# A wider look-ahead for PSUM banks in a hand-ordered attention and feed-forward kernel, new planner costs, and a subtraction that changes engine

## The chip, the core and the metric

The kernel runs on one core of a Trainium2 chip. A core has TensorE (matrix products, written to PSUM), VectorE (DVE), ScalarE (ACT), GpSimd (POOL) and SyncE (SP), which run their own instruction streams and meet at semaphores; here SP issues nearly all the DMAs. PSUM holds eight banks of 128 x 512 f32. The metric is the time of one execution in microseconds (us), the median over several.

## The reference

One transformer block with adaptive normalisation, on x of shape (2, 2048, 256), all in float32:

```python
mod = (silu(c) @ wmod).reshape(2, 6, 1, 256)      # sa, ca, ga, sb, cb, gb; |ga|, |gb| at least 0.25
h = layernorm(x) * (1 + ca) + sa
q, k, v = h @ wq.T, h @ wk.T, h @ wv.T            # 16 heads of 16, in 4 groups; 4 heads of keys and values
att = softmax(causal(q @ k.T / 4))                # per batch and head, 2048 x 2048
x = x + ga * ((att @ v) @ wo.T)
h = layernorm(x) * (1 + cb) + sb
out = x + gb * (relu(h @ W1 + b1) @ W2 + b2)      # 256 -> 1024 -> 256
```

## The kernel before

**Tiling.** Each batch of 2048 rows is cut into four chunks of 512 (`CHUNK`), eight chunks `c` in all; `local(c)` is the chunk's place in its batch. The heads are taken in four groups `g` of four (one group shares keys and values). A round is a pair (c, g): 512 queries of four heads against all the 4 x (local(c) + 1) tiles of 128 keys up to the diagonal. So the rounds of chunks 0 and 4 have four key tiles and those of chunks 3 and 7 have sixteen.

**Steps of a round.** `max`: queries (128) times keys (512), written to a bank; DVE reduces each row to its maximum (L978), or, where the causal mask cuts the block, adds the mask and reduces in one instruction (L983) whose full-size output goes to a throw-away buffer `scratch`. `negmax` and `maxrows` turn the round's maxima into two rows that SP copies by DMA below the queries (L786), so that the `scores` product (keys times queries, 128 x 512 for one head) already holds score minus maximum. ACT takes the exponential of each scores bank (L910) into `probs`, POOL zeroes what lies above the diagonal in diagonal tiles (L880), and `values` multiplies the four heads' probabilities with the values, summed over the round in bank 6 (L1141). ACT copies the sum out (L928); `turn` divides by the sum of exponentials on DVE (L1026 to L1037).

**Projections and feed-forward.** While the rounds of chunk c run, the work of its neighbours is mixed in as `fill` steps. In the rounds with g = 0: the normalisation of chunk c + 1 (`ln1`, `xn1`: DVE statistics L1010 to L1020, POOL L834 and L836, ACT L918), its transposes `xT` (L1190), and the output projection `wo` of chunk c - 1. With g = 1: `kv` and `q` of chunk c + 1, and `ln2`, `xn2`, `hT` (transposes) and half of `up` of chunk c - 1. With g = 2: the other half of `up`. With g = 3: `down`. After chunk 7 what is left (`wo`, `ln2`, `hT`, `up`, `down` of chunk 7) runs with no attention beside it.

**High and low parts.** The projections `kv`, `q` and `up` keep float32 precision by three faster products of high and low parts. For each transposed half n = 0, 1 of `xT` or `hT`, ACT writes `hT` from the bank with scale and shift (L950), then its rounded high part `h_parts[0]` (L953), and DVE subtracts to get the low part `h_parts[1]` (L1084); TensorE waits for it (`s_h`) at the head of each k of the product. 32 such subtractions are made. POOL makes similar subtractions for the lowest parts of q and k (L872) and once for W1 (L867).

**The order.** All the engines walk one list of steps, `plan`, so within an engine the order is that of the plan. `make_plan` places the steps, and `fit` then replays them on a cost model of the engines (class `Model`) and takes, of four streams (scores, values, maxima, the rest), the step that could start first, within a window of 16. The model also assigns the banks: seven banks (0 to 5 and 7) are shared by scores, maxima and fills, and each step takes the one that the model expects to be free first. At run time TensorE waits for the previous user of that bank and for nothing else (`wait_bank`). `RING` limits the model's look-ahead:

```python
when = [min(self.free.values())] + (self.exps[-RING:][:1] if len(self.exps) >= RING else [])
```

A `scores` step may start, in the model, once the exponential RING steps back is done; a `max` step likewise with `self.frees`. `RING` is also the number of `scratch` slots; the masked maximum waits on `s_max_free` so that a slot is written again only after its earlier use.

Of the kernel before, what the change touches and what calls it, by code (L numbers as in the profile page):

```python
# [38 lines left out]
F32 = mybir.dt.float32  # L39
F32R = mybir.dt.float32r  # L40
BF16 = mybir.dt.bfloat16
ACT = mybir.ActivationFunctionType
# [21 lines left out]
VW = 32  # L64
RING = 3
DMA = 16
# [11 lines left out]
GATE_STEPS = 4  # L78
PROBS = 3
SCALES = 6  # L80

# [19 lines left out]
def local(c):  # L101

    return c % CHUNKS
# [39 lines left out]
class Model:  # L143
# [103 lines left out]
    def take(self, step):  # L247
# [21 lines left out]
        elif kind == "max":  # L269
            width = max_width(step)  # L270
            busy = width if step[5] < local(step[1]) else width + 80
            self.frees.append(self.on_dve(busy, self.on_pe(0.423 * width, ready)))
# [8 lines left out]
        elif kind == "turn":  # L281
            _, c, g = step
            self.done[("oT", GROUPS * c + g)] = self.on_dve(CHUNK, ready)
            self.on_dve(CHUNK // 2, self.dve + DVE_LATENCY)
            if g % DH:
# [5 lines left out]
        elif kind in ("xn1", "xn2"):  # L291
            done = self.on_act(1.1 * D, ready)
            if step[2] == CT - 1:
# [9 lines left out]
        elif kind == "fill":  # L303
# [15 lines left out]
            if what in ("xT", "hT"):  # L319
                bank = self.on_act(1.1 * CHUNK, done)  # L320
                self.done[("h", what, c, n)] = self.on_dve(CHUNK, self.on_act(CHUNK, self.act))
            elif what in ("q", "kv"):
                if what == "kv":
                    self.done[("vT", c)] = self.on_act(CHUNK, done)
                bank = self.done[("rest", what, c, n)] = self.on_dve(CHUNK, self.on_act(CHUNK, done))
            elif what == "v":
                bank = self.done[("v", c)] = self.on_dve(CHUNK // 2, done)
            elif what == "up":
                bank = self.done[("relu", c, n)] = self.on_act(1.1 * CHUNK, done)
            elif what in ("wo", "down"):  # L330
                bank = self.done[(what, c, n)] = self.on_dve(CHUNK, done)
# [168 lines left out]
def adaln_block(nc, x, w_q, w_kv, w_o, w_up, b_up, w_down, b_down, cond, w_mod, out):  # L500
# [56 lines left out]
    with ExitStack() as ctx:  # L557
# [48 lines left out]
        values = sb("values", [P, SLOTS * CT, GROUPS, VW])  # L606
        scratch = sb("scratch", [P, RING, CHUNK], BF16)
        row_max = sb("row_max", [P, GH, CT, CHUNKS])
# [191 lines left out]
        def _(pool):  # L800
# [27 lines left out]
            for step in plan:  # L828
# [35 lines left out]
                elif step == ("split", "up"):  # L864

                    pool.wait_ge(s_w_hi, 3)
                    nc.gpsimd.tensor_tensor(wup[1][:], wup_raw, wup[0][:].bitcast(F32),  # L867
                                            ALU.subtract).then_inc(s_w, 1)
                elif kind == "middle":
                    n = column(step)  # L870
# [15 lines left out]
        def _(act):  # L886
# [14 lines left out]
            for step in plan:  # L901
# [42 lines left out]
                if what in ("xT", "hT"):  # L944

                    norm, b = ("xT", "hT").index(what), c // CHUNKS
                    if c == 0:
# [3 lines left out]
                                         bias=mod[:, norm, n, b:b + 1]).then_inc(done, 1)  # L951
                    wait_drained(act, what, c, n)
                    nc.scalar.activation(h_parts[0][:, n, :], hT[:, n, :], ACT.Copy).then_inc(s_h_hi, 1)  # L953
                elif what == "q":
# [14 lines left out]
        def _(dve):  # L969
            for step in plan:  # L970
                kind = step[0]
                if kind == "max":
# [6 lines left out]
                    else:  # L979
                        wide = (i + 1) * P  # L980
                        wait_past(dve, s_max_free, n - RING + 1)
                        wait_apart(dve, s_max_ready, maxes.at(step))
                        nc.vector.tensor_tensor_reduce(scratch[:, n % RING, 0:wide], psum[:, bank, 0:wide],  # L983
                                                       causal[:, CHUNK - wide:], 1.0, NEG, ALU.add, ALU.max,
# [96 lines left out]
                elif what in ("xT", "hT"):  # L1081

                    dve.wait_ge(s_h_hi, hs.at(step))
                    nc.vector.tensor_tensor(h_parts[1][:, n, :], hT[:, n, :], h_parts[0][:, n, :].bitcast(F32),  # L1084
                                            ALU.subtract).then_inc(s_h, 1)
                elif what in ("wo", "down"):
# [175 lines left out]
```

## Time and profile before

| | |
|---|---|
| median of 3 runs (lowest to highest) | 1145.49 us (1145.07 to 1146.15) |
| the profiled execution, its own time | 1144.76 us |
| its span in the trace | 1143.0 us |
| busy: PE, DVE, ACT, POOL | 1067.4, 869.3, 758.1, 194.2 us |
| granted TensorE clock, mean | 0.981 of full speed |

PE's busy time is the union of its matmuls from start to modelled end. Consecutive matmuls overlap, so a PE that is called busy may still start its steps later than it could. PEld is the weight load, which runs ahead of its matmul. An "idle before" in brackets is the engine's own idle time, with the instruction that ended it.

### The profile page before, as it was taken

Reading aid. Unit: us, or ns where it says so; the run is one execution under the profiler, and the core shown is the slowest. Engines: PE = TensorE matmul, PEld = TensorE weight load, DVE = VectorE, ACT = ScalarE, POOL = GpSimd, SP = SyncE. Lnnn points to the kernel's source line nnn. Section 1 sums busy time; section 2 is a strip of 40 time slices with the busy share of each in tenths; the row PEclk is TensorE's granted clock in tenths of the full one; section 3 lists DMA queues with packets and bytes.
Section 4 is the critical chain, followed back from the end, with each engine's and each line's share of the span. In section 5 each row is a group of like instructions: output and inputs, shape, how many; then the busy total and the mean of one; then the engine's idle time right before and its main releaser. Section 6 shows DMA issues by size and latency. Waiting matters only on the chain.

```text
span 1143.0 us, 38026 instructions
## 1 busy us (share of the span) xinstructions
PE 1067.4 (93%) x16128; PEld 570.6 (50%) x16128; DVE 869.3 (76%) x2298; ACT 758.1 (66%) x1567; POOL 194.2 (17%) x351
## 2 busy tenths in 40 slices
PE   6588999999999999999989989999999999999978
PEld 5343455644455444545545545564445554444455
DVE  3799978988879999783586867898887999887020
ACT  5356666388774778777775467648877567877941
POOL 4342221112110102101141142111211001010020
PEclk9798999999999999999999999999999999999999
DMA  9600040002200002100123205000220000000000
GB/s 274 96 3 2 5 68 2 22 21 47 26 2 12 30 3 50 23 2 2 40 38 36 77 15 71 3 21 2 49 25 2 12 12 2 2 3 2 2 20 19
DMA packets 32378, 32.77 MB, mean 29 GB/s; under 512 B 4560, under 2 KB 31440, under 8 KB 32208
## 3 DMA queue, kind: packets, MB, share of 16 engines
q1 hardware_dynamic: 31664, 29.81, 13.4%
q8 instruction: 127, 2.08, 0.8%
q10 hardware_dynamic: 544, 0.53, 0.1%
q14 instruction: 43, 0.35, 0.1%
HBM read 10.10 MB, written 4.19 MB: 13 GB/s over the span
## 4 chain that ended last, share of the span: by engine, by line
PE 73%; ACT 13%; DVE 4%; issue 3%; POOL 1%; DMA 1%; SPq 0%; DVEq 0%; POOLq 0%; ACTq 0%
PE psum L1102 45%; PE psum L1141 18%; ACT probs L910 8%; PE psum L1108 4%; PE psum L1109 3%; PE psum L1110 3%; ACT xn L918 2%; DVE row_max L978 2%; ACT hT L950 1%; ACT h_part L953 1%; DVE scratch L983 1%; DMA q_stack<-part 1%; ACT o_sb L928 1%; POOL probs L880 0%; DVE stats L1010 0%
## 5 line engine op out<-in xcount | busy, mean ns | idle before, releaser
L910 ACT ACTIVATE probs<-psum 128x512 f32<-128x512 f32 (+3 forms) x1280 | 597.5, 541 | 259.9 <-PE psum L1102 256.7
L978 DVE TENSOR_REDUCE row_max<-psum 128x1 f32<-128x512 f32 x768 | 499.1, 684 | 42.2 <-PE psum L1102 39.8
L1102 PE MATMUL psum<-k_stack,q_stack 96*32 96x512 bf16 (+3 forms) x5120 | 403.8, 353 | 10.0 <-DVE row_max L983 2.5
L1102 PE MATMUL psum<-q_stack,k_stack 98*32 98x512 bf16 (+3 forms) x5120 | 394.2, 352 | 15.7 <-issue 5.5
L1141 PE MATMUL psum<-probs,values 128*32 128x512 f32 (+3 forms) x2560 | 296.7, 533 | 10.5 <-POOL probs L880 5.3
L983 DVE CUSTOM_DVE_ANT_0 scratch<-psum,causal 128x128 bf16<-128x128 f32 (+3 forms) x512 | 242.1, 483 | 69.7 <-issue 52.8
L1102 PEld LDWEIGHTS psum<-k_stack,q_stack 96*32 96x32 bf16 x5120 | 146.1, 97 | 198.5 <-issue 55.2
L1102 PEld LDWEIGHTS psum<-q_stack,k_stack 98*32 98x32 bf16 x5120 | 150.1, 97 | 172.7 <-ACT probs L910 36.7
L880 POOL TENSOR_SCALAR_AFFINE_SELECT probs<-probs 128x256 f32<-128x256 f32 x256 | 103.9, 408 | 756.5 <-ACT probs L910 754.3
L1102 PE MATMUL psum<-wdown_g,relu 128*32 128x256 f32 x2048 | 131.1, 379 | 0.0
L1141 PEld LDWEIGHTS psum<-probs,values 128*32 128x32 f32 x2560 | 78.7, 111 | 61.0 <-ACT probs L910 11.6
L1102 PEld LDWEIGHTS psum<-wdown_g,relu 128*32 128x32 f32 x2048 | 70.3, 109 | 36.2 <-issue 2.8
L965 ACT ACTIVATE relu<-psum,bup 128x512 f32<-128x512 f32 x64 | 44.0, 687 | 59.3 <-PE psum L1110 59.3
L1108 PE MATMUL psum<-h_part,wup 128*128 128x512 f32 x128 | 56.3, 440 | 7.1 <-ACT probs L910 4.1
L1109 PE MATMUL psum<-h_part,wup 128*128 128x512 f32 x128 | 52.2, 408 | 0.0
L1110 PE MATMUL psum<-h_part,wup 128*128 128x512 f32 x128 | 51.9, 406 | 0.0
L1026 DVE STREAM_TRANSPOSE o_tok<-o_sb 128x512 f32<-128x512 f32 x32 | 22.5, 703 | 36.9 <-ACT o_sb L928 36.9
L1084 DVE TENSOR_TENSOR h_part<-hT,h_part 128x512 fp32r<-128x512 f32 x32 | 22.4, 699 | 36.0 <-ACT h_part L953 35.7
L1091 DVE TENSOR_TENSOR xs<-psum,xs 128x512 f32<-128x512 f32 x32 | 22.1, 689 | 35.2 <-PE psum L1102 35.0
L918 ACT ACTIVATE xn<-xs,shift,rstd 128x256 f32<-128x256 f32 x64 | 33.5, 611 | 13.8 <-POOL shift L836 13.6
L983 DVE DVE_READ_ACCUMULATOR2_ANT row_max<- 128x1 f32 x512 | 42.3, 83 | 0.0
L872 POOL TENSOR_TENSOR part<-rest,part 128x512 bf16<-128x512 f32 x24 | 27.8, 1164 | 65.7 <-ACT part L938 65.7
(85 smaller groups left out, 573.6 us busy)
## 6 DMA issues: line engine op xcount, KB each, us to landing
q_stack<-part SPq DMA_DIRECT2D x96, 128.0 KB, 4.7
xs<-x SPq DMA_DIRECT2D x8, 512.0 KB, 3.8
out<-xs SPq DMA_DIRECT2D x16, 256.0 KB, 2.2
k_stack<-part SPq DMA_DIRECT2D x48, 64.0 KB, 3.0
wdown_g<-w_down SPq DMA_DIRECT2D x2, 1024.0 KB, 10.3
relu<-w_mod SPq DMA_DIRECT2D x1, 1024.0 KB, 7.9
probs<-w_up SPq DMA_DIRECT2D x1, 1024.0 KB, 10.5
relu<-w_mod ACTq DMA_DIRECT2D x1, 512.0 KB, 5.6
```

Source lines behind the costliest of these rows:

```text
L872: nc.gpsimd.tensor_tensor(part[2][:, n, :], rest[:, n, :], part[1][:, n, :], ALU.subtract).then_inc(s_lo, 1)
L880: nc.gpsimd.affine_select(out=p, in_=p, compare_op=ALU.is_ge, fill=0.0, base=0, pattern=[[0, 2], [1, P]], channel_multiplier=-1).then_inc( ...
L910: nc.scalar.activation(probs[:, u % PROBS, h, first:], psum[:, bank_of[step], first:], ACT.Exp, scale=SCALE).then_inc(s_exp, 1)
L918: last = nc.scalar.activation(xn[:, i, :], xs[:, c % CHUNKS, i, :], ACT.Identity, scale=rstd[:, i:i + 1], bias=shift[:, i:i + 1])
L965: nc.scalar.activation(relu[:, n, :], src, ACT.Relu, bias=bup[:, n:n + 1]).then_inc(done, 1)
L978: nc.vector.tensor_reduce(to, psum[:, bank, :], AX_X, ALU.max).then_inc(s_max_free, 1)
L983: nc.vector.tensor_tensor_reduce(scratch[:, n % RING, 0:wide], psum[:, bank, 0:wide], causal[:, CHUNK - wide:], 1.0, NEG, ALU.add, ALU.max ...
L1102: last = nc.tensor.matmul(to[slices(t, VW)], w[:, slices(t, VW)], moving, start=start, stop=stop, skip_group_check=True)
L1108: nc.tensor.matmul(to, w[0], h[0], start=start, stop=False)
L1109: nc.tensor.matmul(to, w[1], h[0], start=False, stop=False)
L1110: return nc.tensor.matmul(to, w[0], h[1], start=False, stop=stop)
L1141: last = nc.tensor.matmul(psum[slices(m, VW), OUT_BANK, first:], values[:, key_tile(c, j), g, :], probs[:, u % PROBS, m, first:], start=(j ...
```

## The change

`RING` goes from 3 to 4, in the model alone. `scratch` gets a size of its own, `SCRATCH = 2` slots, and its wait follows. Several costs in the model change. The ACT copy of the high part comes for both halves after both `hT` writes, and the low part is subtracted by GpSimd, except for the first chunk's `xT`. None of it changes what is computed.

```diff
-RING = 3
+RING = 4
+SCRATCH = 2
         elif kind == "max":
-            busy = width if step[5] < local(step[1]) else width + 80
+            busy = width if step[5] < local(step[1]) else width + 8
         elif kind == "turn":
-            self.done[("oT", GROUPS * c + g)] = self.on_dve(CHUNK, ready)
-            self.on_dve(CHUNK // 2, self.dve + DVE_LATENCY)
+            self.done[("oT", GROUPS * c + g)] = self.on_dve(1.26 * CHUNK, ready)
+            self.on_dve(1.7 * CHUNK // 2, self.dve + DVE_LATENCY)
         elif kind in ("xn1", "xn2"):
-            done = self.on_act(1.1 * D, ready)
+            done = self.on_act(2.06 * D, ready)
             if what in ("xT", "hT"):
-                bank = self.on_act(1.1 * CHUNK, done)
-                self.done[("h", what, c, n)] = self.on_dve(CHUNK, self.on_act(CHUNK, self.act))
+                bank = self.on_act(1.26 * CHUNK, done)
+                if n == DH - 1:
+                    for k in range(DH):
+                        high = self.on_act(1.14 * CHUNK, self.act + 100 - 100 * k)
+                        first = (what, c) == ("xT", 0)
+                        self.done[("h", what, c, k)] = self.on_dve(CHUNK, high) if first else self.on_pool(1160, high)
             elif what == "up":
-                bank = self.done[("relu", c, n)] = self.on_act(1.1 * CHUNK, done)
+                bank = self.done[("relu", c, n)] = self.on_act(1.26 * CHUNK, done)
-        scratch = sb("scratch", [P, RING, CHUNK], BF16)
+        scratch = sb("scratch", [P, SCRATCH, CHUNK], BF16)
         # GpSimd
+                elif ends(step) and step[1] in ("xT", "hT") and step[3] == DH - 1 and step[1:3] != ("xT", 0):
+                    _, what, c, _, _ = step
+                    for k in range(DH):
+                        pool.wait_ge(s_h_hi, hs.at(fill_end(what, c, k)))
+                        nc.gpsimd.tensor_tensor(h_parts[1][:, k, :], hT[:, k, :], h_parts[0][:, k, :].bitcast(F32),
+                                                ALU.subtract).then_inc(s_h, 1)
         # ScalarE
-                    wait_drained(act, what, c, n)
-                    nc.scalar.activation(h_parts[0][:, n, :], hT[:, n, :], ACT.Copy).then_inc(s_h_hi, 1)
+                    if n == DH - 1:
+                        for k in range(DH):
+                            wait_drained(act, what, c, k)
+                            nc.scalar.activation(h_parts[0][:, k, :], hT[:, k, :], ACT.Copy).then_inc(s_h_hi, 1)
         # VectorE
-                        wait_past(dve, s_max_free, n - RING + 1)
+                        wait_past(dve, s_max_free, n - SCRATCH + 1)
-                    dve.wait_ge(s_h_hi, hs.at(step))
-                    nc.vector.tensor_tensor(h_parts[1][:, n, :], hT[:, n, :], h_parts[0][:, n, :].bitcast(F32),
-                                            ALU.subtract).then_inc(s_h, 1)
+                    if c == 0 and what == "xT" and n == DH - 1:
+                        for k in range(DH):
+                            dve.wait_ge(s_h_hi, hs.at(fill_end(what, c, k)))
+                            nc.vector.tensor_tensor(h_parts[1][:, k, :], hT[:, k, :], h_parts[0][:, k, :].bitcast(F32),
+                                                    ALU.subtract).then_inc(s_h, 1)
```

## Rows read from the trace of the kernel before

**Rows 1.** The page: busy time by engine, and the last chain's shares by engine.

```profile
PE 1067.4 (93%) x16128; PEld 570.6 (50%) x16128; DVE 869.3 (76%) x2298; ACT 758.1 (66%) x1567; POOL 194.2 (17%) x351
...
PE 73%; ACT 13%; DVE 4%; issue 3%; POOL 1%; DMA 1%; SPq 0%; DVEq 0%; POOLq 0%; ACTq 0%
```

**Rows 2.** Groups by form: line, operation, shapes, count | busy us, mean ns | idle before.

```profile
L1102 PE MATMUL psum<-k_stack,q_stack 96*32 96x512 bf16 x3584 | 328.5, 384 | 4.4 <-DMA q_stack<-part 1.5 <-DVE rest L1074 1.0 <-ACT probs L910 0.7
...
L1141 PE MATMUL psum<-probs,values 128*32 128x512 f32 x1792 | 235.5, 597 | 6.0 <-ACT probs L910 2.2 <-POOL probs L880 2.0 <-ACT o_sb L928 1.2
...
L1102 PE MATMUL psum<-wdown_g,relu 128*32 128x256 f32 x2048 | 131.1, 379 | 0.0
```

**Rows 3.** Timeline near 469 us, TensorE: start, length, engine, instruction, idle before.

```profile
468.62 0.39 PE L1102 MATMUL psum<-k_stack,q_stack 96*32 96x512 bf16 x4
...
468.84 1.03 PE L1141 MATMUL psum<-probs,values 128*32 128x512 f32 x8
...
469.28 0.11 PEld L1102 LDWEIGHTS psum<-k_stack,q_stack 96*32 96x32 bf16 x4 [0.31 <-DVE row_max L978]
469.70 0.39 PE L1102 MATMUL psum<-k_stack,q_stack 96*32 96x512 bf16 x4
```

**Rows 4.** Windows: stretch, its length, busy time (count) by engine, clock, DMA.

```profile
0.00:53.30 53.30, 30.36 (x217) 22.20 (x219) 28.29 (x98) 22.50 (x37) 20.01 (x29) 0.90 0.87 198
53.30:103.10 49.80, 41.18 (x700) 20.63 (x700) 45.36 (x160) 25.86 (x68) 19.77 (x38) 0.84 0.01 3
...
337.30:383.50 46.20, 46.20 (x836) 26.72 (x832) 43.20 (x96) 23.99 (x50) 3.28 (x9) 1.00 0.03 9
383.50:428.20 44.70, 43.28 (x702) 19.24 (x698) 41.00 (x98) 35.28 (x72) 4.57 (x11) 1.00 0.06 20
428.20:480.70 52.50, 51.87 (x706) 26.05 (x699) 43.64 (x104) 42.02 (x85) 10.77 (x15) 1.00 0.23 40
```

**Rows 5.** Waits over the span: engine, line <- releaser: us in total, times, longest.

```profile
PEld psum L1102 <- ACT probs L910: 76.7, 245, 1.3
...
PEld psum L1102 <- DVE row_max L978: 43.1, 136, 1.0
...
DVE h_part L1084 <- ACT h_part L953: 35.7, 30, 5.8
...
PEld psum L1102 <- DVE row_max L983: 26.3, 73, 2.5
...
PE psum L1190 <- ACT xn L918: 7.0, 7, 2.2
```

**Rows 6.** Timeline near 390 us: ACT's four normalisations and the transposes.

```profile
389.90 2.08 ACT L918 ACTIVATE xn<-xs,shift,rstd 128x256 f32<-128x256 f32 x4
...
392.13 0.63 PE L1190 MATMUL psum<-ident,xn 128*128 128x128 f32 x4 [0.87 <-ACT xn L918]
```

**Rows 7.** Timeline near 455 us, DVE: a masked maximum and the next one.

```profile
454.69 0.55 DVE L983 CUSTOM_DVE_ANT_0 scratch<-psum,causal 128x384 bf16<-128x384 f32 x1
...
455.17 1.98 DVE L978 TENSOR_REDUCE row_max<-psum 128x1 f32<-128x512 f32 x3
```

**Rows 8.** Groups by form: the two kinds of subtraction.

```profile
L1084 DVE TENSOR_TENSOR h_part<-hT,h_part 128x512 fp32r<-128x512 f32 x32 | 22.4, 699 | 36.0 <-ACT h_part L953 35.7
...
L872 POOL TENSOR_TENSOR part<-rest,part 128x512 bf16<-128x512 f32 x24 | 27.8, 1164 | 65.7 <-ACT part L938 65.7
```

**Rows 9.** Timeline of the start, TensorE's first scores.

```profile
53.28 1.47 PE L1102 MATMUL psum<-q_stack,k_stack 98*32 98x512 bf16 x12 [5.55 <-issue]
```

**Rows 10.** Timeline of the last chunk's `hT` and `up`.

```profile
1108.43 2.35 POOL L844 TENSOR_TENSOR xs<-xs,bdown_g 128x1024 f32<-128x1024 f32 x1 [2.19 <-ACT xn L918]
...
1109.16 0.78 ACT L950 ACTIVATE hT<-psum,mod 128x512 f32<-128x512 f32 x1 [0.81 <-PE psum L1190]
...
1111.30 0.63 ACT L953 ACTIVATE h_part<-hT 128x512 fp32r<-128x512 f32 x1
...
1111.43 0.76 PE L1108 MATMUL psum<-h_part,wup 128*128 128x512 f32 x1 [1.87 <-issue]
```

More of the change, by code:

```diff
@@ L980, in _ @@
                         wide = (i + 1) * P
-                        wait_past(dve, s_max_free, n - RING + 1)
+                        wait_past(dve, s_max_free, n - SCRATCH + 1)
                         wait_apart(dve, s_max_ready, maxes.at(step))
-                        nc.vector.tensor_tensor_reduce(scratch[:, n % RING, 0:wide], psum[:, bank, 0:wide],
+                        nc.vector.tensor_tensor_reduce(scratch[:, n % SCRATCH, 0:wide], psum[:, bank, 0:wide],
                                                        causal[:, CHUNK - wide:], 1.0, NEG, ALU.add, ALU.max,
```

## The prediction

> **What bounds the kernel now.** I read the page first. It calls TensorE busy for 93% of the span and gives it 73% of the last chain, ACT 13%, DVE 4% [rows 1]. That busy share can't be taken at its word, because matmuls overlap in it. The reader is to see in the timeline what a step really takes: a 512-column group of four narrow matmuls starts 0.22 us before the next step (468.62 to 468.84), a `values` step 0.86 us (468.84 to 469.70) [rows 3]. With these spacings and the counts of the forms [rows 2] TensorE's whole work is: scores and maxima of full width, 2 x 3584 / 4 = 1792 groups x 0.216 = 387 us; the narrower ones, 768 groups of 256 columns on average, 83; `values`, 1792 / 8 x 0.866 = 194 and 42 for the narrower; `down` 2048 / 16 x 0.866 = 111 and `wo` a quarter of that, 28; 88 fills of six matmuls at 1.38 us (the model's figure, which the timeline keeps within 0.02) 122; transposes and the rest 16. Together 983 us of the 1143 us span. The other 160 us are what any change of order can touch.
>
> Where they lie, by stretch [rows 4]. Up to the first scores 53.3 us hold about 14 us of TensorE work: 39 us lost, most of it loads and a serial start. The four rounds of chunk 0 take 49.8 us for some 30 us of work with DVE busy 45.4: 20 us, bound by DVE. In round (2, 3), at 337.3, nearly nothing is lost (46.2 us for about 46). In round (3, 0), at 383.5, scores, values and the next round's maxima are 12.5 us each, `wo` 3.5 and the transposes 0.9, together 42 against 44.7; round (3, 1), at 428.2, by the same sum with its fills loses 4. So the rounds with g = 0 and 1, which carry normalisation and `hT`, lose 3 to 5 us each where those with g = 3 lose under 1; over the three long chunks of each batch this is 36 + 35 us, and chunk 4 adds 13. What follows the last scores loses the remaining 15 or so.
>
> The waits say for whom [rows 5]. A weight load runs ahead of its matmul, so part of every idle time there is ordinary: the 0.31 us at 469.28 lost nothing, as the matmul behind it still started 0.86 after the one before [rows 3]. I take 0.2 us of each as ordinary (0.1 and 0.3 are the ends). Waits on ACT's exponentials are then 76.7 - 245 x 0.2 = 28 us of true loss (3 to 52), those on DVE's maxima 43.1 + 26.3 - 209 x 0.2 = 28 us (7 to 49). The starts of all steps, read one by one, put 30 on ACT and 27 on DVE, 15 of the latter ahead of chunk 1. With the 7.0 us in which the transposes wait for `xn`, about 35 us hang on ACT, and 12 on DVE from chunk 1 on.
>
> **The change, part by part.**
>
> *DVE loses the low parts.* 30 of 32 subtractions at 699 ns [rows 8] leave it: 21 us. With them goes the wait in front, 35.7 us in 30 times [rows 5], since DVE stood at the head of its queue for ACT's copy while full maxima banks lay behind. So DVE is freed of up to 57 us. It doesn't bound the long rounds (41.0 of 44.7 us busy at 383.5, 43.6 of 52.5 at 428.2 [rows 4]), and so only its share of TensorE's loss can come back: those are the 12 us above, part of them where DVE has just come back from such a pair. The ends are 0 and 12; I take half, -6 us.
>
> *The model's costs.* Today `xn` is costed at 52 + 0.83 x 282 = 286 ns; the trace has four in 2.08 us, about 490 ns each [rows 6]. So the model believes ACT back at the exponentials 0.8 us too early, 16 times, and puts the transposes too early: at 392.13 TensorE stood 0.87 us for them. The new cost is 52 + 0.83 x 527 = 490. The masked maximum was costed as 65 + 1.04 x (384 + 80) = 548 ns; the trace has 0.48 us from the start of one to the next [rows 7], and the new formula gives 473. Both corrections are true to the trace. The full maximum stays at 597 ns against (1.98 - 0.69) / 2, some 0.64 [rows 7], so the model is now optimistic on DVE throughout.
>
> *RING 4.* TensorE's order may run one more scores bank ahead of ACT and one more maximum ahead of DVE. In an ACT burst (four `xn`, 2.08 us; `hT` and its high part, 1.4 us a half) that lets TensorE do a step or two of 0.22 us before it stands. There are about 46 such bursts (16 of `xn`, 14 pairs of `hT`, 16 of `q` and `kv`): at most 46 x 0.44 = 20 us, and nothing where all seven banks are taken. Of the 35 us that hang on ACT I give this and the costs together a third, -12 us; the ends are 0 and -28.
>
> *The low parts on GpSimd.* The nearest row is L872, also 128 x 512 with two SBUF inputs: 1164 ns [rows 8]. A pair takes 2.33 us there against 1.4 on DVE; 30 of them add 35 us to an engine that is busy 194 us [rows 1], so it never bounds. For `xT` the product that needs the low part is 46 or more steps later in today's plan, and the delay is hidden by these. For `hT` `up` follows 7 to 9 steps later; the first half's low part comes about 0.9 us later, the second's 0.7, and today's `up` starts at about that time, for the ACT banks: 0.2 us at seven places, +1.5 us. Masks behind it in GpSimd's queue (L880, for which `values` waits) lie 5 to 8 steps later at five of the `hT`, up to 1 us late: +2 us, between 0 and +5.
>
> The Trainium skill speaks against this part: its page "GPSIMD Engine Reference", section 4.1 Engine selection, puts elementwise work on VectorE and calls GpSimd about 2 times slower for operations with two inputs. The trace's rows have 1164 against 699 ns, a ratio of 1.67 [rows 8]. By the page's factor a pair would take 2.8 us, and the sum would be half a microsecond a pair worse wherever it isn't hidden, 1 or 2 us over the kernel.
>
> *The end.* Nothing covers the last `hT`. Today its low parts are made beside ACT's copies, and `up` starts at 1111.43. After the change the copies would end at about 1110.9 and 1111.45, since the second `hT` write goes first. GpSimd is busy with L844 until 1110.78 [rows 10] and then makes the parts by about 1112.1 and 1113.3: `up` starts 0.7 to 0.8 later and its second half 0.5. +0.7 us.
>
> *The start.* The first scores stand 5.55 us until 53.28 for the negated maxima's DMA [rows 9], which SP issues behind the stack DMAs of chunk 1, and those wait for GpSimd. `kv` of chunk 1 gets its low part 1.1 us later, but DVE can make the gates 3 to 4 us earlier, in place of waiting for ACT's high part (its longest such wait, 5.8 us [rows 5]). The cheaper masked maxima also let the model put two or three more in front of the scores, 0.4 us each of DVE work that chunk 0 lacks today. -1 us, between -3 and +2.
>
> *Scratch with two slots.* The masked maximum now waits for the one but last instead of the last but two. That one ended a whole maximum earlier, and the previous may still run: nothing. If it took away the 0.07 us by which two neighbours overlap [rows 7], 512 of them would cost DVE 36 us, 128 of these in or before chunk 0: up to +9 us on the path.
>
> The sum: -6 - 12 + 1.5 + 2 + 0.7 - 1 = about -15 us, with the caution that some of the first two are the same waits: -13. Against the profiled execution's own 1144.8 us that is 1131.8; the median lies 0.7 higher, so 1132.5 us.
>
> **The rivals.**
>
> *Hardly any of it comes back.* The loss is in chains that a deeper look-ahead doesn't shorten (exponential to `values`, stack DMAs), and -3 us of DVE relief is all: 1142.5 us. For it speaks that TensorE already loses under 1 us in the rounds with g = 3. Against it, that the waits on ACT are many and short [rows 5].
>
> *Too many claims on seven banks* (the other side). Four scores, four maxima and two fills are ten claims where there were eight. The model then gives each step a bank that it thinks only just free, and as it undercosts the exponential (477 ns against 0.51 to 0.54 in a row) and the full maximum (597 against 640), TensorE stands there in earnest. The -12 us then don't come, some -3 remain of the other terms, and if the 56 us of true loss grow by a fifth, 11 us, the kernel comes to 1153.5. It decides, with the -12 missing, from a growth by a twentieth, which is under 0.01 us on each of the 454 waits; with them, from a quarter. For it speaks that the loads of scores and maxima which wait for ACT or DVE wait for banks already today [rows 5]; against it, that the costs come nearer to the trace.
>
> *GpSimd late on the path.* If the pair stands in front of masks or `up` at full length, 2.3 us less the 1.4 of DVE at 14 places, and the masks 1 us at as many, it costs 14 x 0.9 + 14 = 27 us against the 18: 1154.5. The planner knows of this cost (`on_pool(1160)`), which speaks against it.
>
> *The gain is larger.* Half of the 71 us lost in the long chunks comes back with a part of chunk 4: 1108 to 1118 us.
>
> **How the numbers follow.** The forecast has 0.52 (own range 1124 to 1141), hardly any 0.20 (half of it under the 0.2%, which is 2.3 us and about what a measurement of this kernel tells from no change), too many claims 0.16, GpSimd late 0.06, larger gain 0.06. Faster: 0.52 + 0.11 + 0.06 = 0.69; same 0.09 + 0.02 = 0.11; slower 0.14 + 0.06 = 0.20. The range for 8 in 10 leaves out the larger gain beyond 1118 and the upper half of the two slower cases: 1118 to 1149 us.
>
> **What the profile after would show.** DVE's busy time down by 21 us and the wait at its L1084 gone but for the first pair; GpSimd's up by 35. The loads' waits on L910 down by some 12 us or more, the transposes' wait on `xn` near 0 instead of 7.0. The rounds at g = 0 and 1 shorter by 1 to 2 us, those at g = 3 as they were. The start of `up` in the last chunk 0.7 us later after its transposes. I am wrong if the waits on L910 and the maxima grow with the same counts, if masks (L880) appear as TensorE's releasers for long times, or if the model's order moves projections so late that stack DMAs end waits.

## The result, and the profile after

| | median (lowest to highest), 20 runs each | profiled execution | its span |
|---|---|---|---|
| before | 1146.33 us (1143.28 to 1150.55) | 1144.76 us | 1143.0 us |
| after | 1143.81 us (1138.99 to 1147.47) | 1144.71 us | 1143.0 us |

The ratio after to before is 0.9974, with a 95% interval of 0.9963 to 0.9986: the kernel is about 3 us faster, a little more than the measurement can tell from nothing. The forecast was 13 us. The two profiled executions have the same span by chance; that of before lies 1.6 us under its median, that of after 0.9 above. So the profiles show what changed inside the span, and the medians what it came to.

The page after, busy time and the last chain's shares [rows 1]:

```profile
PE 1073.7 (94%) x16128; PEld 569.4 (50%) x16128; DVE 858.7 (75%) x2268; ACT 749.0 (66%) x1567; POOL 232.0 (20%) x381
...
PE 75%; DVE 7%; ACT 6%; issue 5%; POOL 2%; DMA 0%; SPq 0%; DVEq 0%; ACTq 0%; POOLq 0%
```

ACT's share of the chain fell from 13 to 6%, as an added look-ahead ought to make it; DVE's rose from 4 to 7%, although 30 instructions had left DVE. That is the first sign. Stretches after, the rounds of [rows 4] where they now lie, with round (2, 1) and (6, 1) added (length, busy time by engine, granted clock, DMA share):

```profile
0.00:58.50 58.50, 33.53 (x221) 24.11 (x222) 32.15 (x100) 22.05 (x37) 23.68 (x31) 0.85 0.81 181
58.50:106.30 47.80, 40.65 (x700) 19.94 (x702) 43.36 (x155) 25.53 (x68) 19.95 (x38) 0.86 0.01 3
258.50:306.30 47.80, 45.27 (x567) 23.23 (x563) 36.92 (x91) 33.21 (x69) 12.95 (x17) 0.93 0.31 43
339.40:385.20 45.80, 45.80 (x824) 25.28 (x817) 42.71 (x96) 24.15 (x50) 3.27 (x9) 1.00 0.03 9
385.20:429.10 43.90, 43.20 (x704) 19.23 (x699) 40.02 (x96) 34.91 (x74) 7.05 (x13) 1.00 0.06 20
429.10:480.40 51.30, 51.02 (x707) 24.98 (x702) 43.71 (x104) 40.65 (x82) 12.85 (x17) 1.00 0.26 41
801.60:849.20 47.60, 45.07 (x563) 23.18 (x559) 36.84 (x91) 33.18 (x68) 12.94 (x17) 0.93 0.31 43
```

and round (2, 1) before:

```profile
259.20:303.20 44.00, 41.98 (x553) 21.12 (x547) 35.05 (x91) 34.05 (x70) 11.11 (x16) 1.00 0.34 47
```

Chunk 0, (3, 0) and (3, 1) became shorter by 2.0, 0.8 and 1.2 us. But the start is 5.2 us longer, and the rounds (2, 1) and (6, 1) are each some 3.8 us longer, at a granted clock of 0.93 in place of 1.00. Taken from first scores to first scores over the whole span, in us against before: start +5.2, chunk 0 -2.1, rounds with g = 0 of the other chunks -4.6, g = 1 +7.6, g = 2 -9.9, g = 3 +4.1, the last stretch (from the first scores of round (7, 3) to the end) -0.3. Fills moved between the rounds of a chunk, so g = 2 and g = 3 are to be read together; the start and g = 1 are where something was lost.

The timeline of after, inside round (2, 1), shows one such loss. The lines give start, length and engine; a meeting is, from here on, the product `ctx_tok` running at the same time as GpSimd's bias addition to `xs`:

```profile
266.95 2.35 POOL L849 TENSOR_TENSOR xs<-xs,bdown_g 128x1024 f32<-128x1024 f32 x1 [2.66 <-ACT xn L929]
267.11 0.25 DVE L1041 RECIPROCAL inv_sum<-o_tok 128x16 f32<-128x16 f32 x1
267.39 2.20 DVE L1043 TENSOR_TENSOR ctx_tok<-o_tok,inv_sum 128x256 f32<-128x256 f32 x1
...
270.12 0.62 PE L1117 MATMUL psum<-k_stack,q_stack 96*32 96x512 bf16 x4 [1.83 <-DVE row_max L996]
...
271.69 0.63 PE L1125 MATMUL psum<-h_part,wkv 128*128 128x512 f32 x1
...
272.11 0.63 PE L1123 MATMUL psum<-h_part,wkv 128*128 128x512 f32 x1
```

The product that divides by the sums (`ctx_tok`) started 0.44 us after GpSimd's bias addition and ended 0.3 us after it: 2.20 us for work that takes 0.42. The maxima behind it came late, TensorE stood 1.83 us, and its clock fell: from then to 276 the matmuls of the fills follow each other at 0.42 us. Before, the same product was made ahead of the addition, and they follow at 0.23 us; but one such meeting was there already, at 136.88, in the trace that the prediction was made from:

```profile
136.63 2.37 POOL L844 TENSOR_TENSOR xs<-xs,bdown_g 128x1024 f32<-128x1024 f32 x1 [2.18 <-ACT xn L918]
...
136.88 2.41 DVE L1030 TENSOR_TENSOR ctx_tok<-o_tok,inv_sum 128x256 f32<-128x256 f32 x1
...
266.97 0.42 DVE L1030 TENSOR_TENSOR ctx_tok<-o_tok,inv_sum 128x256 f32<-128x256 f32 x1
...
267.36 2.38 POOL L844 TENSOR_TENSOR xs<-xs,bdown_g 128x1024 f32<-128x1024 f32 x1 [2.55 <-ACT xn L918]
...
269.15 0.40 PE L1110 MATMUL psum<-h_part,wkv 128*128 128x512 f32 x1
...
269.38 0.39 PE L1108 MATMUL psum<-h_part,wkv 128*128 128x512 f32 x1
```

The granted clock after, in a window of round (2, 1):

```profile
270.00:276.00 6.00, 5.88 (x16) 3.91 (x16) 3.17 (x8) 1.07 (x2) 0.00 (x0) 0.50 0.01 4
```

0.50 is 1.2 GHz, the lower of the two levels. After has three meetings at full length: 2.20 us at 267.39, 2.19 at 810.48 and 2.57 at 977.95. The first two stand in rounds (2, 1) and (6, 1), each with a stall of 1.83 us and a stretch at 1.2 GHz; the third cost a stall of 2.03 us at 980.78, with the clock at 1.00 behind it. Before has one at full length (136.88) and one of 0.82 us.

The start has the same thing, from the subtraction that was moved. In after, where `xT` of chunk 1 meets the gates:

```profile
29.51 2.06 DVE L1064 SCALAR_TENSOR_TENSOR relu<-relu,gate 128x1024 f32<-128x1024 f32 x1
...
31.12 3.25 POOL L878 TENSOR_TENSOR h_part<-hT,h_part 128x512 fp32r<-128x512 f32 x2 [0.64 <-ACT h_part L966]
...
31.60 1.64 DVE L1067 TENSOR_SCALAR relu<-relu 128x1024 f32<-128x1024 f32 x1
...
32.83 0.47 PE L1123 MATMUL psum<-h_part,wkv 128*128 128x512 f32 x1 [3.92 <-POOL h_part L878]
...
33.27 2.18 DVE L1069 SCALAR_TENSOR_TENSOR gate<-relu 128x1024 f32<-128x1024 f32 x1
```

and the gates before:

```profile
31.59 1.23 DVE L1051 SCALAR_TENSOR_TENSOR relu<-relu,gate 128x1024 f32<-128x1024 f32 x1
32.85 0.69 DVE L1054 TENSOR_SCALAR relu<-relu 128x1024 f32<-128x1024 f32 x1
33.58 1.23 DVE L1056 SCALAR_TENSOR_TENSOR gate<-relu 128x1024 f32<-128x1024 f32 x1
```

Each engine pays here: the two subtractions take 3.25 us instead of twice 1.26 (the shortest of the 30), the three gate instructions 5.88 instead of 3.15. The first of the three was done before the moved subtractions had got far; what it met is one of GpSimd's old ones (L883, 1.22 us at 29.26), which the gates came after in the kernel before. TensorE stood 3.92 us for the low part, `kv` started 3.1 us later than before (29.76), and the granted clock from 34 to 40 us is 0.50 where before has 1.00. The first scores come at 58.51 instead of 53.28 [rows 9]. Not all of the 3.1 us by which `kv` is late hangs on GpSimd: the transposes ahead of it already start 1.6 us later than before (27.87 against 26.25), 0.7 of it because chunk 0's own `kv`, whose high parts now come after both `hT` writes, stood 2.27 us in place of 1.56. GpSimd's part is the other 1.4 us, 3.92 us of standing against 2.48.

By form, after (count | busy us, mean ns | idle before), [rows 8] answer the first two:

```profile
L878 POOL TENSOR_TENSOR h_part<-hT,h_part 128x512 fp32r<-128x512 f32 x30 | 38.4, 1301 | 71.8 <-ACT h_part L966 71.8
...
L883 POOL TENSOR_TENSOR part<-rest,part 128x512 bf16<-128x512 f32 x24 | 27.7, 1164 | 76.4 <-ACT part L949 76.4
```

And the waits of after, to be set against [rows 5]:

```profile
PEld psum L1117 <- ACT probs L921: 90.5, 272, 1.7
...
PEld psum L1117 <- DVE row_max L991: 45.8, 142, 1.5
PEld psum L1117 <- DVE row_max L996: 31.1, 87, 2.3
...
PE psum L1205 <- ACT xn L929: 3.7, 3, 2.2
```

The waits on the exponentials and on the maxima both grew. By these rows alone one would call the look-ahead a failure; the experiments say otherwise.

### The profile page after: what moved, and what is told of

Same layout as the page of the kernel before. It is cut to its first block, busy times and chain, and to the rows that moved or that the text cites. A ratio compares the mean times of both kernels' runs of the same rounds, so it can differ in the third digit from the quotient of the medians.

```text
span 1143.0 us, 38026 instructions
## 1 busy us (share of the span) xinstructions
PE 1073.7 (94%) x16128; PEld 569.4 (50%) x16128; DVE 858.7 (75%) x2268; ACT 749.0 (66%) x1567; POOL 232.0 (20%) x381
## 4 chain that ended last, share of the span: by engine, by line
PE 75%; DVE 7%; ACT 6%; issue 5%; POOL 2%; DMA 0%; SPq 0%; DVEq 0%; ACTq 0%; POOLq 0%
PE psum L1117 46%; PE psum L1156 17%; PE psum L1123 4%; PE psum L1124 4%; PE psum L1125 3%; ACT probs L921 3%; DVE row_max L991 2%; DVE scratch L996 2%; ACT xn L929 1%; DVE stats L1023 1%; PE psum L1205 1%; POOL h_part L878 1%; ACT hT L961 1%; DVE o_tok L1039 0%; ACT o_sb L939 0%
## 5 line engine op out<-in xcount | busy, mean ns | idle before, releaser
L1117 PE MATMUL psum<-q_stack,k_stack 98*32 98x512 bf16 (+3 forms) x5120 | 389.1, 351 | 14.2 <-ACT probs L921 4.9
L1117 PEld LDWEIGHTS psum<-q_stack,k_stack 98*32 98x32 bf16 x5120 | 145.8, 96 | 177.7 <-ACT probs L921 56.9
L1106 DVE TENSOR_TENSOR xs<-psum,xs 128x512 f32<-128x512 f32 x32 | 22.1, 690 | 43.1 <-PE psum L1117 43.0
L878 POOL TENSOR_TENSOR h_part<-hT,h_part 128x512 fp32r<-128x512 f32 x30 | 38.4, 1301 | 71.8 <-ACT h_part L966 71.8
L883 POOL TENSOR_TENSOR part<-rest,part 128x512 bf16<-128x512 f32 x24 | 27.7, 1164 | 76.4 <-ACT part L949 76.4
## 6 DMA issues: line engine op xcount, KB each, us to landing
probs<-w_up SPq DMA_DIRECT2D x1, 1024.0 KB, 10.3
```

The source lines that it names most:

```text
L878: nc.gpsimd.tensor_tensor(h_parts[1][:, k, :], hT[:, k, :], h_parts[0][:, k, :].bitcast(F32), ALU.subtract).then_inc(s_h, 1)
L1117: last = nc.tensor.matmul(to[slices(t, VW)], w[:, slices(t, VW)], moving, start=start, stop=stop, skip_group_check=True)
```

## The experiments

Two readings were set against each other. By the first (A), the look-ahead and the costs bring roughly what was forecast, and what is lost is lost where an instruction of DVE with two inputs in SBUF meets one of GpSimd. By the other (B), hardly any of the look-ahead comes back, and the low parts' move is all the gain there is. Each kernel was timed in five rounds beside the kernel before (medians 1146.43, 1146.27 and 1147.48 us in the three groups of runs); ratios are to it, with 95% intervals. The kernel after was timed in a group of its own, so what is set against it goes by the ratios; a difference of two ratios is known to some 3 us.

### The three parts alone

**ring_alone**: the model's look-ahead alone.

```diff
-RING = 3
+RING = 4
...
+SCRATCH = 3
...
(the scratch buffer and its wait go by SCRATCH, so it keeps its three slots)
```

> The kernel before with RING = 4 in the model and nothing else (scratch keeps its three slots). Theory A (look-ahead and costs do give back TensorE's waits, and the low parts on GpSimd cost most of it again): 4 to 8 us faster than before. Theory B (the order gives hardly anything back, and the 3 us of the whole change are DVE's relief): within 1.5 us of before.

Measured: 1146.01 us, 0.9997 (0.9977 to 1.0017). Nothing, as B had it, where A expected 4 to 8 us. The weight loads' waits on the exponentials rose instead of falling, from 245 times and 76.7 us to 320 times and 113.4 us, at the same time of the kernel. Its profile has one long meeting, 2.32 us at 687.21 beside a bias addition of 2.37 us.

**costs_alone**: RING stays 3, only the cost lines change.

```diff
-            busy = width if step[5] < local(step[1]) else width + 80
+            busy = width if step[5] < local(step[1]) else width + 8
...
-            done = self.on_act(1.1 * D, ready)
+            done = self.on_act(2.06 * D, ready)
...
(and the new costs of turn, hT and relu)
```

> The kernel before with the five new costs in the model alone (masked maximum, turn, xn, the copy of xT and hT, relu); RING 3, low parts on DVE. Theory A: 3 to 6 us faster, with the transposes' wait on xn near 1 us in place of 7.0. Theory B: within 1.5 us.

Measured: 1137.75 us, 0.9935 (0.9911 to 0.9959), 7.5 us faster than before by the ratio, more than the 3 to 6 of A, and the best of the three. But the transposes' wait on `xn`, expected near 1 us, is 6.5 us in 5 times against 7.0 in 7; in ring_alone it is 3.6 in 3. So the new cost of `xn` didn't do what it was meant for, and which of the five costs brings the gain was not tried. This order has no full-length meeting; its longest product takes 0.85 us.

**low_alone**: the move of the low parts with its cost entries, RING 3, three slots, the old costs elsewhere.

```diff
+                elif ends(step) and step[1] in ("xT", "hT") and step[3] == DH - 1 and step[1:3] != ("xT", 0):
...
+                        nc.gpsimd.tensor_tensor(h_parts[1][:, k, :], hT[:, k, :], h_parts[0][:, k, :].bitcast(F32),
+                                                ALU.subtract).then_inc(s_h, 1)
...
```

> The changed kernel with RING 3 and the old costs: what is left of the change is ACT's order of the high copies and the low parts on GpSimd, with GpSimd's cost in the model. Theory A: 2 to 5 us slower than before, most of it ahead of the first scores, which start at about 58 us in place of 53.3. Theory B: 2 to 3 us faster.

Measured: 1142.60 us, 0.9975 (0.9956 to 0.9995): 2.9 us faster, as B had it and not A, though its first scores come at 57.9 us, as late as in after, and it has one meeting of 2.40 us at 140.2.

**xt1_on_dve**: the kernel after, but the low parts of chunk 1's `xT` stay on DVE, as those of chunk 0 do.

```diff
-                        first = (what, c) == ("xT", 0)
+                        first = what == "xT" and c < 2
...
-                    if c == 0 and what == "xT" and n == DH - 1:
+                    if c < 2 and what == "xT" and n == DH - 1:
...
(and GpSimd's condition leaves the same two out)
```

> The changed kernel with the low parts of chunk 1's xT on DVE as well, as those of chunk 0 are. In the trace after, these two subtractions on GpSimd take 3.25 us beside DVE's gates, which take 2.06, 1.64 and 2.18 us in place of 1.23, 0.69 and 1.23. Theory A: both come back to their lengths, the first scores start 3 to 4 us earlier than at 58.5, and the kernel is 3 to 4 us faster than after. Theory B: the start hides it, since the first scores wait for SP's DMAs in either kernel: within 1 us of after.

Measured: 1139.71 us, 0.9950 (0.9931 to 0.9968), 2.8 us under after by the ratios, near the 3 to 4 of A; the two intervals just overlap. The gates are back at their old lengths:

```profile
32.69 1.23 DVE L1064 SCALAR_TENSOR_TENSOR relu<-relu,gate 128x1024 f32<-128x1024 f32 x1
33.95 0.69 DVE L1067 TENSOR_SCALAR relu<-relu 128x1024 f32<-128x1024 f32 x1
34.67 1.23 DVE L1069 SCALAR_TENSOR_TENSOR gate<-relu 128x1024 f32<-128x1024 f32 x1
```

and the first scores come at 55.46 in place of 58.51. The three meetings in the rounds remained (2.20, 2.19, 2.57 us), so the start is one loss and they are another. The parts alone add up to -0.3 - 7.5 - 2.9 = -10.7 us where the whole change has -3: together they lose what they don't lose apart.

### The meetings taken out

If the length of GpSimd's instruction sets how long DVE is held, then cutting it up shortens every meeting and leaves the order of the plan as it is. The bias addition, one instruction of 128 x 1024 elements, becomes four of 128 x 256. In the next two expectations A says that the meetings are what the rounds (2, 1) and (6, 1) lose, B that the order itself is to blame:

```diff
-nc.gpsimd.tensor_tensor(xs[:, slot], xs[:, slot],
-                        bdown_g[:].unsqueeze(1).to_broadcast([P, CT, D]), ALU.add).then_inc(s_bias, 1)
+for i in range(CT):
+    last = nc.gpsimd.tensor_tensor(xs[:, slot, i], xs[:, slot, i], bdown_g[:], ALU.add)
+last.then_inc(s_bias, 1)
```

**bias_in_4_after**: the kernel after with this cut and nothing else.

> The changed kernel with GpSimd's addition of the bias to xs (one instruction, 2.35 us) cut into four of a quarter each. In the trace after, DVE's ctx_tok product (two SBUF inputs, 0.42 us alone) takes 2.20, 2.19 and 2.57 us where it meets that addition, at 267, 810 and 978 us; TensorE then stands 2 us and its clock falls to half for about 5. Theory A (the meeting with a long GpSimd instruction is what the rounds (2, 1) and (6, 1) lose): the product is held up for under 0.7 us, the two rounds come from 47.8 to about 44 us each, and the kernel is 5 to 9 us faster than after. Theory B (the order is to blame and the meeting only moves a wait): within 1.5 us of after.

Measured: 1132.80 us, 0.9878 (0.9856 to 0.9900): 11 us faster than after by the ratios, more than the 5 to 9 us of A, from an edit that makes GpSimd's own work longer (2.98 us for the four instead of 2.35). Its timeline at the same place:

```profile
266.51 2.98 POOL L850 TENSOR_TENSOR xs<-xs,bdown_g 128x256 f32<-128x256 f32 x4 [2.67 <-ACT xn L929]
...
266.94 0.57 DVE L1043 TENSOR_TENSOR ctx_tok<-o_tok,inv_sum 128x256 f32<-128x256 f32 x1
...
268.04 0.40 PE L1117 MATMUL psum<-k_stack,q_stack 96*32 96x512 bf16 x4 [0.20 <-DVE row_max L996]
```

The product takes 0.57 us, TensorE's stall falls from 1.83 to 0.20, and its clock stays up through the round:

```profile
258.00:301.40 43.40, 42.50 (x563) 21.53 (x559) 35.29 (x91) 33.25 (x68) 13.63 (x20) 1.00 0.34 48
```

Rounds (2, 1), (6, 1) and (7, 1) are shorter than in after by 4.4, 4.3 and 1.6 us. These 10.3 us are nearly all of the 11.8 us between the two spans (1143.0 and 1131.2). Of the other 29 rounds 23 are as long as in after within 0.1 us, and the one large exception is (5, 0), 1.4 us shorter: the cut works where the meetings are and leaves the rest alone.

**bias_in_4_before**: the same cut in the kernel before.

> The kernel before with the same cut of the bias addition. It has one such meeting, at 136.9 us in round (1, 1), which took DVE 2.41 us. Theory A: 1 to 3 us faster than before. Theory B: within 1 us.

Measured: 1144.94 us, 0.9985 (0.9969 to 1.0000). The round with its one meeting, (1, 1), went from 36.1 to 34.0 us in the profiles. So the cut is worth some 1.7 us in the old order, not clear of nothing, and 11 us in the new one: the 9 us between are what the new order's meetings cost more than the old one's.

**ring_and_costs**: the first two parts together, RING 4 and the costs, the low parts left on DVE.

> The kernel before with RING 4 (scratch at three slots) and the five costs, low parts on DVE. Alone RING 4 gave 0.9997 and the costs 0.9935. If the parts add up: 7 to 8 us faster than before. If a deeper look-ahead spoils what the true costs give, as more banks are claimed: 3 us faster or less.

Measured: 1144.67 us, 0.9988 (0.9973 to 1.0004). Here RING seems to spoil what the costs had brought (7.5 us down to 1.4), as the rival of too many claims on the banks would have it, and as the expectation's second case says. But its products took 19.8 us in all against 14.2 in costs_alone:

```profile
L1031 DVE TENSOR_TENSOR ctx_tok<-o_tok,inv_sum 128x256 f32<-128x256 f32 x32 | 19.8, 620 | 1.1
```

with 2.12, 2.19 and 2.57 us for three of them (at 262, 807 and 975 us), and the low parts of `xT` and `hT` are on DVE in this kernel. It's the changed order that brings the meetings in the rounds; the low parts aren't needed for them.

The same trace shows that the clock doesn't follow from the stall alone. At its first meeting TensorE stands as long as in after, for the same reason and ahead of the same fills, and the clock stays up:

```profile
265.10 0.40 PE L1103 MATMUL psum<-k_stack,q_stack 96*32 96x512 bf16 x4 [1.83 <-DVE row_max L984]
...
265.10:271.00 5.90, 5.90 (x62) 3.42 (x66) 4.83 (x11) 2.96 (x6) 1.16 (x1) 1.00 0.11 34
```

At its third full-length meeting it stands 2.03 us, as in after, and there the granted clock from 977.5 to 983.5 us is 0.50, where in after it stayed at 1.00.

**bias_in_4_xt1_on_dve**: after with the cut and with chunk 1's `xT` low parts on DVE.

> The changed kernel with both repairs: bias addition in four, and chunk 1's low parts on DVE (alone 0.9950 of before). If the two are separate losses, 8 to 12 us faster than after, 1132 to 1136 us.

Measured: 1129.27 us, 0.9853 (0.9830 to 0.9876), 3.5 us under bias_in_4_after in the same group of runs (2.9 by the ratios, whose intervals overlap) and 14 us under after by the ratios, more than the 8 to 12 expected. It is the fastest of all, 17 us under before.

### The parts again, without long meetings

With the bias addition in four in every one of them, the parts can be told apart. Edits as above.

**ring_bias_in_4**: RING 4 and the cut.

> The kernel before with RING 4 alone and the bias addition in four. RING 4 alone had one long meeting, at 687 us in round (5, 1) (2.32 us), and gave 0.9997 of before. If meetings mask what the look-ahead gives: 0.996 to 0.998. If the look-ahead alone gives nothing: as the kernel before with the cut alone, 0.9985.

**costs_bias_in_4**: the costs and the cut.

> The kernel before with the five costs alone and the bias addition in four. The costs alone had no meeting of ctx_tok with the bias addition at all and gave 0.9935; so, if the meetings are the whole of what the cut repairs, this is the same, 0.993 to 0.9945.

**ring_costs_bias_in_4**: RING 4, the costs and the cut.

> The kernel before with RING 4, the costs and the bias addition in four. Without the cut the pair gave 0.9988 with three long meetings (2.12, 2.19 and 2.57 us at 262, 807 and 975 us). If those masked the gain: 0.989 to 0.992, at least 7 us faster than without the cut. If RING 4 spoils what the costs give by its claims on banks: 0.996 or more.

**low_bias_in_4**: the low parts and the cut.

> The low parts on GpSimd with RING 3 and the old costs, and the bias addition in four. Without the cut 0.9975, with one long meeting at 140 us (2.40 us) as before had. Expected 0.9955 to 0.9965: 1 to 2 us for that meeting.

| bias addition in four, and | median us | ratio to before (95%) | as one instruction |
|---|---|---|---|
| nothing else (bias_in_4_before) | 1144.94 | 0.9985 (0.9969 to 1.0000) | 1 |
| RING 4 (ring_bias_in_4) | 1143.61 | 0.9982 (0.9965 to 0.9999) | 0.9997 |
| costs (costs_bias_in_4) | 1139.58 | 0.9934 (0.9911 to 0.9958) | 0.9935 |
| RING 4 and costs (ring_costs_bias_in_4) | 1137.33 | 0.9917 (0.9893 to 0.9942) | 0.9988 |
| low parts (low_bias_in_4) | 1143.01 | 0.9970 (0.9955 to 0.9986) | 0.9975 |
| all of the change (bias_in_4_after) | 1132.80 | 0.9878 (0.9856 to 0.9900) | 0.9974 |

RING 4 gives nothing here either, as the second case of its expectation says, so its one meeting had hidden nothing; low_bias_in_4 came out at 0.9970, a little above the 0.9955 to 0.9965 expected. The order with the costs alone, which had no long meeting, gains nothing by the cut (0.9935 and 0.9934). The order with RING 4 and costs, which had three, gains 8 us. Without meetings RING doesn't spoil the costs: the two together are at least as good as the costs alone (by 2 us, which the intervals don't separate). And the whole change is worth 0.9985 - 0.9878, 12.3 us: of it RING and costs 7.8 and the low parts, with the scratch slots, on top of them 4.5. The last is the difference of two groups of runs whose intervals overlap.

## Why the prediction was right in sign and wrong in size

**The sum.** The forecast was 13 us, measured are 3. The terms for the low parts, -6 + 1.5 + 2 + 0.7 - 1 = -2.8, came out by themselves at -2.9 (low_alone). That agreement is partly luck: the start was put at -1 and lost instead (first scores at 57.9 us), and for the masks, put at +2, TensorE waited no longer than before (5.0 us against 5.3). So what is missing is missing from the other term, -12 us for RING 4 and the costs.

**The step that failed.** It is that term: "Of the 35 us that hang on ACT I give this and the costs together a third, -12 us". The pair measured -1.4 us (ring_and_costs). Two things were wrong in it. First, it counts only what a new order gives back to TensorE, and puts at nothing, without a reason, what the new order does to DVE's products beside GpSimd's additions. That cost, which stands nowhere in the sum, is what the cut gave back: 11.0 us in the kernel after, of which three rounds show 10.3, less the 1.7 us that it gave in the kernel before, 9.3 us; in ring_and_costs it is 8.1 less 1.7. Second, where the meetings are out of the way the pair gives 7.8 us and not 12, which lies just outside the noise, and not by the mechanism named: the costs give 5.8 of it alone and RING 0.3, with more waits on ACT and not fewer. Without meetings the whole change gives 12.3 us, near the 13, because what the pair gives less is made up by the low parts, which then give 4.5 and not 2.8, and by the 2 us that the sum took off for caution.

The sentence that 30 subtractions "add 35 us to an engine that is busy 194 us, so it never bounds" has the same gap. GpSimd was costed by its own time and by who waits for its results, never by what its instructions do to a DVE instruction that runs at the same time. For the low parts that cost some 3 us at the start (xt1_on_dve); the long meetings in the rounds are with an addition that was on GpSimd before the change. The trace of before held the evidence: 2.41 us at 136.88 in a group whose median is 0.426 us. The prediction didn't look at any group's longest member.

The Trainium skill describes this: "SBUF — State Buffer", sections "SBUF: two separate sides" and "Who interferes with whom", says that DVE and GpSimd share one pair of ports as an exclusive lock, that a DVE instruction with two SBUF inputs contends for it with a GpSimd instruction that reads SBUF, and that whoever starts second is blocked for the whole instruction of the other. The rows agree: 2.20 us beside the rest of a 2.35 us addition, 0.57 us where the addition is cut. The prediction weighed a page on GpSimd's speed, not this one, and speed was the smaller matter.

**DVE loses the low parts.** The wait at the head of its queue is gone but for the first pair, as forecast (4.1 us, once). Its busy time fell by 10.6 us, not 21: the low parts did take 21 us with them, but the products became longer by 3.8 us (16.3 to 20.1 in all), the conversion and subtraction of the negated maxima by 3.2 and the gates by 2.7, where they met GpSimd's instructions.

**GpSimd.** Busy +38 us against +35. The pair takes 2.60 us, not 2.33: the subtraction that writes fp32r is 1.26 us at its shortest where the row that was used, with a bf16 output, has 1.16, and those that meet DVE took up to 1.72.

**The waits on L910.** They were to fall by 12 us; they rose from 76.7 to 90.5, and those on the maxima from 43.1 and 26.3 to 45.8 and 31.1, with more waits and not with the same counts. It is RING 4 that raises them (113.4 in ring_alone), while in costs_alone they fell to 65.6 and in low_alone to 69.5. As a test of the gain of the whole it was badly chosen, for in bias_in_4_after, 11 us faster, they are 91.4 us:

```profile
PEld psum L1117 <- ACT probs L921: 91.4, 276, 1.7
```

Each of the 272 waits of after is 0.33 us on average, little above the 0.31 us that [rows 3] showed to be ordinary; a total of them can't be set against a gain of the same size.

**The transposes' wait on `xn`.** 3.7 us in 3 times in place of 7.0 in 7, where near 0 was forecast; one wait is 2.2. It fell with RING 4 (3.6 in ring_alone) and not with the cost of `xn` that was meant for it (6.5 in costs_alone).

**The rounds.** g = 0 in (2, 0) and (3, 0) shorter by 1.1 and 0.8 us (forecast 1 to 2), g = 3 in (2, 3) by 0.4 (forecast none); g = 1 shorter by 1.2 in (3, 1), longer by 3.8 in the two rounds where a meeting stood with a fall of the clock, and longer by 1.8 in (5, 1) with no long meeting.

**The end.** `up` starts at 1112.53 instead of 1111.43, with the transposes at the same time: 1.1 us later against 0.7. The high copy let GpSimd begin at 1111.17 and not at about 1110.9, which is 0.3 of the difference, and the pair took 2.50 us and not 2.33:

```profile
1108.40 2.35 POOL L849 TENSOR_TENSOR xs<-xs,bdown_g 128x1024 f32<-128x1024 f32 x1 [2.19 <-ACT xn L929]
1111.17 2.50 POOL L878 TENSOR_TENSOR h_part<-hT,h_part 128x512 fp32r<-128x512 f32 x2 [0.43 <-ACT h_part L966]
...
1112.53 0.77 PE L1123 MATMUL psum<-h_part,wup 128*128 128x512 f32 x1 [2.84 <-issue]
```

**The start.** Forecast -1 (between -3 and +2), found +5.2 between the profiled executions. The reason given, that DVE could make the gates earlier, held (28.78 instead of 30.87), and just that put them beside GpSimd's subtractions; and `kv` was 3.1 us late, not 1.1. The first scores of costs_alone and costs_bias_in_4, whose starts are the same work in the same order, lie at 57.0 and 54.3 us, so the 5.2 of one pair of profiles can't be taken as a size; the timed pairs give 2.8 and 3.5 us for the part that hangs on GpSimd.

**The rivals.** "Too many claims" lost: ring_and_costs looked like it until the cut. "Hardly any comes back" gave 1142.5 us, near the measured time, but for a cause that wasn't at work: the gain was there and was spent again. "GpSimd late on the path" didn't come: TensorE's waits on masks went from 5.3 us in 14 times to 3.2 in 8, and those of its matmuls on the new low parts are 5.3 us, 3.9 of them the one at 32.83. "The gain is larger" lost in every run. What stays open: the two scratch slots were not tried by themselves. The trace of after shows no sign of a cost: the masked maximum at 45.65 us takes 0.55 us and the next starts 0.48 later, as in [rows 7], and the idle time ahead of masked maxima for which the profile shows no cause fell from 52.8 to 23.6 us. And the price of a meeting differs: 4.4, 4.3 and 1.6 us for those of after, about 2 for that of before. The profiles show that TensorE's next steps at 136.88 were `wkv` fills, which wait for no maximum, and it stood 0.22 us; at 267.39, 810.48 and 977.95 a maximum step came first and it stood 1.83, 1.83 and 2.03; and that its clock fell after the first two of these only. In ring_and_costs it fell after the second and third and not the first, so the place and the length of the stall don't settle it; what does stays open. It also means that the price of one meeting, read from one profile, holds for that execution.

## What to carry to other kernels

Before moving or re-ordering work, look at the longest member of each group of DVE instructions with two SBUF inputs, not only at its mean, and find what GpSimd runs beside it: here a product of 0.42 us was held up to 2.15 us longer by an addition of 2.35, and an order that is changed for other reasons changes where they meet. A long GpSimd instruction off the critical path is worth trying in short pieces, even where that makes it slower in sum: here it gave 11 us in the order that had the meetings and nothing in the one that had none. When parts that gain alone don't gain together, take out the suspected side effect from all of them before blaming one.

## What the runs showed of the hardware

- A DVE product with two SBUF inputs was held while GpSimd's addition ran: 0.42 us became 2.20, 2.41 and 2.57 us beside an addition of 2.35 to 2.38 us, and was 0.98 us at most in bias_in_4_after, where the addition is in four.
- GpSimd's instructions became longer too: two subtractions took 3.25 us beside the gates instead of 2.52.
- A one-input instruction from SBUF to SBUF, the gates' `relu<-relu` of 128 x 1024 f32, took 1.64 us there instead of 0.69, and a conversion of 128 x 16 elements to bf16 (L1006) took 1.18 us at 48.81, beside GpSimd's two subtractions of 47.69 to 49.96, instead of 0.17. The reciprocal of 128 x 16 at 267.11, inside the bias addition, took its usual 0.25. The full maxima, which read PSUM, weren't held: none of the 768 took more than 0.694 us.
- A stall of TensorE of 1.83 us stood before the stretch from 270 to 276 us at 1.2 GHz, in which the fills' matmuls of 512 columns followed each other at 0.42 us instead of 0.23. Of the 4.4 us that the cut gave back in this round 1.6 are the stall itself. After the stall of 2.03 us at 980.78 the clock stayed at 2.4 GHz, and so it did in ring_and_costs after one of 1.83 us at 265.10; there it fell after the one of 2.03 us (977.49).
